# Two series of scans made one sequence; for one of sixteen states GpSimd makes the input product in SBUF and ScalarE the decay in PSUM

**Profile.** One profiled execution on the slowest core, in us unless ns is written; L12 is line 12 of the kernel. 1 busy time (PEld: TensorE's weight loads), 2 busy tenths in 40 slices (PEclk: granted clock), 3 DMA queues, 4 the chain that ended last, 5 costly groups with the idle time before them and its releaser, 6 DMA issues. The chain is left out here.

```text
span 4272.6 us, 40154 instructions
## 1 busy us (share of the span) xinstructions
PE 3495.8 (82%) x9266; PEld 1356.6 (32%) x9424; DVE 3875.8 (91%) x2846; ACT 2245.2 (53%) x2692; POOL 3135.5 (73%) x1782
## 2 busy tenths in 40 slices
PE   3888888886788888888888878888878888886888
PEld 1333333332233333333333333333333333332222
DVE  3999999995799999999999999999999999996555
ACT  2333333332655665556665556665556665554655
POOL 3888888885688888888888888888888888883000
PEclk9999999998899999999999999999999999998999
DMA  5555555543455544455554555544555545542232
GB/s 151 169 174 172 170 166 172 170 161 105 145 171 165 172 164 163 167 169 168 170 164 164 167 169 168 168 166 164 168 167 170 167 165 166 168 160 103 98 128 88
DMA packets 250038, 677.73 MB, mean 159 GB/s; under 512 B 55840, under 2 KB 74016, under 8 KB 249856
## 3 DMA queue, kind: packets, MB, share of 16 engines
q1 hardware_dynamic: 249984, 677.10, 47.9%
HBM read 620.69 MB, written 22.74 MB: 151 GB/s over the span
## 5 line engine op out<-in xcount | busy, mean ns | idle before, releaser
L592 POOL TENSOR_TENSOR prod<-hst,c_sb 128x1024 f32<-128x1024 f32 x1024 | 2416.1, 2360 | 637.2 <-DVE hst L1337 608.1
L1337 DVE TENSOR_TENSOR_SCAN hst<-dA,psum 128x1024 f32<-128x1024 f32 x1024 | 2340.1, 2285 | 86.0 <-DVE psum L1326 27.5
L1045 PE MATMUL psum<-prod,ident 128*128 128x512 f32 x4096 | 1995.5, 611 | 3.2 <-POOL prod L592 3.1
L1326 DVE TENSOR_TENSOR psum<-dtu,psum 128x1024 f32<-128x1024 f32 x1024 | 1236.8, 1208 | 6.7 <-PE psum L1035 3.6
L1035 PE MATMUL psum<-bcp,select 128*128 128x512 bf16 x1890 | 595.1, 390 | 620.0 <-DVE hst L1337 588.2
L732 ACT ACTIVATE dA<-dt,wpost 128x1024 f32<-128x1024 f32 x768 | 872.7, 1143 | 433.6 <-DVE hst L1337 422.1
L1045 PEld LDWEIGHTS psum<-prod,ident 128*128 128x128 f32 x4096 | 799.2, 195 | 672.2 <-issue 519.7
L1035 PEld LDWEIGHTS psum<-bcp,select 128*128 128x128 bf16 x2048 | 140.2, 97 | 1397.4 <-DVE hst L1337 1284.9
L1065 PE MATMUL psum<-xin,wpre 128*128 128x512 f32 (+1 forms) x960 | 398.9, 622 | 29.7 <-DMA xin<-R 23.6
L773 ACT ACTIVATE raw<-psum 128x512 f32<-128x512 f32 x128 | 75.8, 594 | 488.4 <-PE psum L1065 488.4
L1457 DVE TENSOR_TENSOR hid<-hid,gbc 128x1024 f32<-128x1024 f32 x128 | 152.7, 1221 | 118.3 <-ACT hid L983 118.1
(11 more groups left out here) (154 smaller groups left out, 2230.6 us busy)
## 6 DMA issues: line engine op xcount, KB each, us to landing
c_sb<-bc_rows SPq DMA_DIRECT2D x1024, 512.0 KB, 3.7
gbc<-gate_rows SPq DMA_DIRECT2D x64, 512.0 KB, 7.5
xin<-stage SPq DMA_DIRECT2D x192, 128.0 KB, 3.7
wpre<-wall_dram_m SPq DMA_DIRECT2D x48, 322.0 KB, 4.1
xin<-R SPq DMA_DIRECT2D x64, 128.0 KB, 3.4
bc_rows<-rows SPq DMA_DIRECT2D x64, 128.0 KB, 3.6
wpre<-wall_dram_m SPq DMA_DIRECT2D x16, 386.0 KB, 4.2
b_parts<-b_parts SPq DMA_DIRECT2D x64, 96.0 KB, 3.7
```

The lines of the kernel that those rows point to most:

```text
L592: nc.gpsimd.tensor_tensor(prod[g_par(s)][:], hst[s % 4][:], c_sb[s % 4][:], ALU.mult).then_inc(ph.prod, 1)
L1045: i = nc.tensor.matmul(ypsum[:, h, :], ident[:], prod[g_par(s)][:, h * HL:(h + 1) * HL], start=(s == 0), stop=(s == NS - 1))
L1326: nc.vector.tensor_tensor(bbc_flat[g_par(s)], dtu[q.par][:], bbc_flat[g_par(s)], ALU.mult).then_inc(ph.dbu, 1)
L1337: nc.vector.tensor_tensor_scan(hst[s % 4][:], dA[s % 4 if m1_kind else q.par][:], bbc_flat[g_par(s)], 0.0, ALU.mult, ALU.add).then_inc(ph. ...
```

**Timings so far.**

| what | value |
|---|---|
| median of three runs | 4273.42 us |
| the profiled execution's own time | 4274.45 us |
| its span | 4272.6 us |
| VectorE (DVE) busy | 3875.8 us, 91% |
| TensorE (PE) busy | 3495.8 us, 82% |
| GpSimd (POOL) busy | 3135.5 us, 73% |
| ScalarE (ACT) busy | 2245.2 us, 53% |
| VectorE busy from 1300 to 3700 us | 2335.76 of 2400 us |
| mean granted TensorE clock | 0.963 |

**Computes.**

```python
x = x + mamba2_twice(_gn(x))                   # two layers, 128 inner channels, 16 states
t = _to_tokens(x)
t = t + mamba_six_times(_ln_t(t))              # six layers, 128 inner channels, 16 states
t = t + expert_ffn(_ln_t(t))                   # 8 experts, top 2
# in every one of the 8 layers, for every image and step:
dt = softplus(...)
h = exp(dt * A) * h + (dt * u) * B_t           # 16 states a channel
y_t = einsum('bds,bs->bd', h, C_t)             # then + D u, times silu(z), projected out
```

**Patch.** The two series become one sequence of 64 items for every engine; the part between them (adding x, centring, scaling) is spread over slots of items 10 to 20, with the adds moved from VectorE to GpSimd. For state 8 of each sequence TensorE spreads no row of B; a DMA does it into SBUF, GpSimd makes the product with dt*u there, and ScalarE writes the decay into the PSUM buffer that is then free. The cubic of the step size is computed by ScalarE (Square, Identity) and GpSimd (product), Ln goes to PSUM, and VectorE takes the minimum alone; two calls a sequence replace four.

```diff
+N_ALL, FIRST1 = (N_M2 + N_M1) * B, N_M2 * B
+MID_IN, MID_MEAN, MID_VAR, MID_OUT = FIRST1 - B + 2, FIRST1 - B + 3, FIRST1 - B + 4, FIRST1 - B + 5
...
+def posts(m):
+
+    return m.n + FIRST1 if m.m1 else 2 * m.n
+
+
+def decays(m):
+
+    return (NS - 1) * m.n + -(NS - 2) * FIRST1 if m.m1 else m.n
...
+    last_plain = MID_IN - MID_IN % 2
+    first_plain = MID_OUT + B + (MID_OUT + B) % 2
+    one(0)
+    one(1)
+    looped(2, last_plain, "m2")
+    for n in range(last_plain, first_plain):
+        one(n)
+    looped(first_plain, N_ALL - 2, "m1")
+    one(N_ALL - 2)
+    one(N_ALL - 1)
...
+OWN = 8
+
+
+def fed(q, s):
+
+    return (NS - 1) * q.n + s + 1 - (1 if s > OWN else 0)
...
+            def load_own(q):
+
+                sp.wait_ge(ph.bc_rows, 16 * (q.n + 1))
+                carry_wait(sp, passed)
+                wait(sp, ph.own_b, q.n)
+                sp.dma_start(b_row[:], bc_dram[q.par][OWN:OWN + 1, :].broadcast_to([P, L])).then_inc(ph.b_row, 16)
...
+                def own_input(q):
+
+                    pool.wait_ge(ph.b_row, 16 * (q.n + 1))
+                    nc.gpsimd.tensor_tensor(own_in[:], dtu[q.par][:], b_row[:], ALU.mult).then_inc(ph.own_b, 1)
...
+                def cubic(m, h):
+
+                    cols = slice(h * HL, (h + 1) * HL)
+                    pool.wait_ge(ph.poly_in, 4 * m.n + 2 * h + 2)
+                    nc.gpsimd.tensor_tensor(absx[:, cols], absx[:, cols], expx[:, cols], ALU.mult).then_inc(ph.cubic, 1)
+
                 def step(m, h):
 
                     cols = slice(h * HL, (h + 1) * HL)
-                    pool.wait_ge(ph.poly, 4 * m.n + 2 * h + 2)
+                    pool.wait_ge(ph.poly, 2 * m.n + h + 1)
...
+                in_slot = 6
+                cubic_slots = (7, 8)
...
+                        if s == 4:
+                            own_input(q)
+                        if left > 0 and s in cubic_slots:
+                            cubic(q + 1, cubic_slots.index(s))
...
+                def own_decay(q):
+
+                    o = V_A + (OWN if q.m1 else 0)
+                    a = wpost[q.par][:, o:o + 1]
+                    act.wait_ge(ph.scan, NS * q.n + OWN - 1)
+                    nc.scalar.activation(bbc_flat[g_par(OWN)], dt[q.par][:], ACT.Exp, scale=a).then_inc(ph.own_a, 1)
...
                 def log_parts(m, s):
 
                     if s in (8, 9):
-                        cols = slice((s - 8) * HL, (s - 7) * HL)
+                        h = s - 8
+                        cols = slice(h * HL, (h + 1) * HL)
                         act.wait_ge(ph.pre_ev, U * m.n + s - 1)
                         nc.scalar.activation(expx[:, cols], absx[:, cols], ACT.Exp, scale=-1.0).then_inc(ph.ex, 1)
-                        if s == 8:
-                            wait(act, ph.poly, 4 * (m.n - 1) + 4)
-                            act.wait_ge(ph.ex, 2 * m.n + 1)
-                            nc.scalar.activation(qbank, expx[:, cols], ACT.Square, bias=half_b).then_inc(ph.poly_in, 1)
+                        act.wait_ge(ph.ex, 2 * m.n + h + 1)
+                        nc.scalar.activation(absx[:, cols], expx[:, cols], ACT.Square, bias=half_b, scale=SERIES).then_inc(ph.poly_in, 1)
+                        act.wait_ge(ph.poly_in, 4 * m.n + 2 * h + 1)
+                        nc.scalar.activation(absx[:, cols], absx[:, cols], ACT.Identity, bias=rest_c).then_inc(ph.poly_in, 1)
                     if s in (10, 11):
                         h = s - 10
                         cols = slice(h * HL, (h + 1) * HL)
                         act.wait_ge(ph.ex, 2 * m.n + h + 1)
-                        wait(act, ph.dt, 2 * m.n)
-                        nc.scalar.activation(logs[:, cols], expx[:, cols], ACT.Ln, bias=one_c).then_inc(ph.ln, 1)
-                        if s == 11:
-                            act.wait_ge(ph.poly, 4 * m.n + 2)
-                            nc.scalar.activation(qbank, expx[:, cols], ACT.Square, bias=half_b).then_inc(ph.poly_in, 1)
+                        act.wait_ge(ph.pre_ev, U * (m.n + 1))
+                        wait(act, ph.poly, 2 * m.n + h)
+                        nc.scalar.activation(qbank, expx[:, cols], ACT.Ln, bias=one_c).then_inc(ph.ln, 1)
...
+                def mid_square(b):
+
+                    act.wait_ge(mid_xc, b + 1)
+                    nc.scalar.activation(msq[:], xc[b % 2][:], ACT.Square).then_inc(mid_sq, 1)
+
+                def mid_power(b):
+
+                    act.wait_ge(mid_var, b + 1)
+                    wait(act, mid_out, b)
+                    nc.scalar.activation(mrs[:], qbank, ACT.Ln, bias=eps_c).then_inc(mid_ln, 1)
+                    act.wait_ge(mid_ln, b + 1)
+                    nc.scalar.activation(mrs[:], mrs[:], ACT.Exp, scale=-0.5).then_inc(mid_rs, 1)
...
+                        if not q.m1 and s == OWN - 2:
+                            own_decay(q)
...
+                            if h == 0 and s + 1 < NS and s + 1 != OWN:
                                 spread_b(q, s + 1)
-                            elif h == 0 and left > 0:
+                            elif h == 0 and s + 1 == NS and left > 0:
...
                 def states(q, s):
 
                     g = NS * q.n + s
-                    if m1_kind:
-                        dve.wait_ge(ph.da, g + 1)
+                    if s == OWN:
+                        dve.wait_ge(ph.own_a, q.n + 1)
+                        dve.wait_ge(ph.own_b, q.n + 1)
+                        wait(dve, ph.prod, g - 3)
+                        nc.vector.tensor_tensor_scan(hst[s % 4][:], bbc_flat[g_par(s)], own_in[:], 0.0, ALU.mult, ALU.add).then_inc(ph.scan, 1)
+                        return
...
-                def step_size(m, j):
-
-                    h, j = divmod(j, 2)
+                def log_part(m, h):
+
                     cols = slice(h * HL, (h + 1) * HL)
-                    ex, ln = expx[:, cols], logs[:, cols]
-                    if j == 0:
-                        dve.wait_ge(ph.ex, 2 * m.n + h + 1)
-                        dve.wait_ge(ph.poly_in, 2 * m.n + h + 1)
-                        nc.vector.scalar_tensor_tensor(out=qbank, in0=qbank, scalar=REST, in1=ex, op0=ALU.add, op1=ALU.mult).then_inc(ph.poly, 1)
-                    if j == 1:
-                        dve.wait_ge(ph.poly, 4 * m.n + 2 * h + 1)
-                        dve.wait_ge(ph.ln, 2 * m.n + h + 1)
-                        nc.vector.scalar_tensor_tensor(out=ln, in0=qbank, scalar=1.0 / 3.0, in1=ln, op0=ALU.mult, op1=ALU.min).then_inc(ph.poly, 1)
-
-                mid_steps = {11: 1, 12: 3}
-                end_steps = {10: 0, 11: 2}
+                    dve.wait_ge(ph.cubic, 2 * m.n + h + 1)
+                    dve.wait_ge(ph.ln, 2 * m.n + h + 1)
+                    wait(dve, ph.dt, 2 * m.n)
+                    nc.vector.tensor_tensor(logs[:, cols], absx[:, cols], qbank, ALU.min).then_inc(ph.poly, 1)
+
+                def mid_centre(b):
+
+                    dve.wait_ge(mid_mean, b + 1)
+                    wait(dve, mid_out, b - 1)
+                    nc.vector.tensor_tensor(xc[b % 2][:], xm[b % 2][:], pbank, ALU.subtract).then_inc(mid_xc, 1)
+
+                log_slots = (10, 11)
 
                 def body(q, first, left):
                     if first:
-                        for j in range(4):
-                            step_size(q, j)
+                        for h in range(2):
+                            log_part(q, h)
                     for s in range(NS):
-                        input_term(q, s)
-                        if left > 0 and s in mid_steps:
-                            step_size(q + 1, mid_steps[s])
+                        if s != OWN:
+                            input_term(q, s)
+                        if left > 0 and s in log_slots:
+                            log_part(q + 1, log_slots.index(s))
...
+                        if s == 14 and q.image_in(MID_MEAN) is not None:
+                            mid_centre(q.image_in(MID_MEAN))
```

More of the change, by code:

```diff
@@ L57, in __init__, with image_in, over_scans, one @@
         self.image = self.n % B
-        self.layer = self.n // B
+        self.kind = kind if k is not None else ("m2" if c < FIRST1 else "m1")
+        self.m1 = self.kind == "m1"
+        self.layer = self.n // B + (-N_M2 if self.m1 else 0)
+        self.since = self.n + -FIRST1
     def __add__(self, d):
[L61 to L81, removed]
+        return Item(self.k, self.c + d, self.kind)
+    def image_in(self, start):
+        b = -1 if self.k is not None else self.c - start
+        return b if 0 <= b < B else None
+def posts(m):
+    return m.n + FIRST1 if m.m1 else 2 * m.n
+def decays(m):
+    return (NS - 1) * m.n + -(NS - 2) * FIRST1 if m.m1 else m.n
+def over_scans(eng, body):
+    def one(n):
+        body(Item(None, n), n == 0, min(2, N_ALL - 1 - n))
+    def looped(start, stop, kind):
+        with eng.Fori(0, (stop - start) // 2) as k:
+            for c in (start, start + 1):
+                body(Item(k, c, kind), False, 2)
```

(188 more changed lines are left out.)

253 lines of the change are left out of this document (123 added, 130 removed).

**Estimate beforehand.** VectorE was taken to bound the kernel while sequences are scanned. 4273 us less 79 for the break and 22 for the first series gave 4172 us; allowing for a shorter wait, 4165 us was predicted, range 4085 to 4210.

**Outcome.** Change in run time: +0.24%.

| kernel | median, us | VectorE busy, us | ScalarE | GpSimd |
|---|---|---|---|---|
| before | 4275.25 (11 runs, 4270.52 to 4276.38) | 3875.8 | 2245.2 | 3135.5 |
| after | 4285.35 (11 runs, 4282.71 to 4285.89) | 3719.1 | 2400.1 | 3434.7 |

The ratio is 1.0024, with a 95% interval of 1.0015 to 1.0033: the change makes the kernel slower by 10 us, a quarter of a per cent but clear of the noise, although VectorE executes 157 us less. The forecast was 4165 us.

A forecast was written before the change was run, and what follows sets the result against it.

The forecast's parts named there:

- The break between the series: VectorE between the two series: the 87 us break goes, about 8 us replaces it, so about 79 us come back.
- The wait in the second series: VectorE waits about 2.4 us for ScalarE's logarithm in each of 48 sequences, as much as the change saved there.
- The first series: In its 16 sequences VectorE waits about 1.1 us for the logarithm, table load included; each keeps 1.4 us, 22 us.
- The forecast's way to the slower side: GpSimd's in-order queue, waiting for ScalarE's squares, holds back scans by 4 us a sequence: about 4430 us; slower 0.06.
- The chances: Whole kernel against the one before: faster 0.92, same 0.02, slower 0.06.

**Why the prediction was wrong.**

It said 4165 us and faster; it was 4285.35 us against 4275.25 us.

**The main cause.** The new step size makes ScalarE's list ahead of the logarithm longer and wants the logarithm one state sooner. VectorE then waited for it in every item, 201 us in all, more than the 157 us of VectorE work that the change takes away. With the old step size put back, and all else of the change kept, the kernel took 4151.35 us; with the new one kept and its two minimum operations one state later, 4184.21 us. Against the two series made one and nothing else (4191.35 us), the new step size added 63 us, the other way of making state 8 (product on GpSimd, decay in PSUM) took off 40 us, and both together added 94 us: 71 us more than the two apart (63 - 40 = 23). The waits account for it: 131 us with the new step size and state 8 as before, 201 us with both. State 8 brings VectorE to the minimum 0.8 us sooner in an item, while the logarithm ends within 0.15 us of where it did without it; what VectorE saves ahead of this wait, it waits.

**The break between the series** (87 us without scan work, less about 8 for what replaces it) was to give 79 us; the merge alone measured 83 us. Right.

**The wait in the second series** was seen, with its place and its cause, but its size was low. It was forecast at 2.4 us and just paid for by 2.5 us of saved work. Measured was 2.87 us: the logarithm ended 13.3 us after the scan of state 6 and not 12.7, since one Square and two Identity lengthened the list by 2.3 us (forecast 1.9) and Abs came 0.2 us later. VectorE also came 0.17 us later than said, and 0.09 us pass from the logarithm's end to the minimum's start. 0.5 us over 48 items is 24 us.

**The price of the waits themselves** was missing from the sum, a term put at nothing. The change counts three semaphores by 15 an item and others by 16, so a looped item needs more register values, and in 9 more states the wait for the product sits on a register instruction ahead of the scan: 3.60 instead of 3.50 us a state, 0.9 us an item. Counting by 16 again gave 27 us. With the old step size, where nothing waits for the logarithm, an item took 57.92 us, which is 58.31 - 1.30 for the product + 0.91. With the wait this makes an item of the second series 59.68 us in place of the 58.3 us forecast (58.31 - 1.30 for the product - 1.20 for the step size + 2.97 at the minimum, its 0.1 us of handover with it, + 0.90 = 59.68). All 48 items, among them six that are written out beside the middle part and cost up to 2.7 us more than before, took 64.5 us more; forecast was nothing.

**The first series** was forecast 22 us faster. Against the merge alone it was 25 us slower (from the first scan of the first series to the first of the second, 947.3 against 922.2 us). The step that failed is the wait there, 1.1 us in the sum and 3.25 us in the looped items. VectorE was where the count for the second series puts it, 10.4 us after the scan of state 6, but the logarithm ended 13.5 us after that scan, where a wait of 1.1 us leaves 11.5. The price of the waits came on top: counting by 16 again took 0.6 us off such an item. Abs started 4.3 us after the scan, and from there it was 9.2 us to the logarithm's end; the forecast doesn't give these parts, so which of them it had too short stays open. It also overlooked that the decay in PSUM needs the Exp table between two Silus, two more table loads of 1.28 us each, but this isn't what failed: without this decay and its loads the logarithm ended 36.79 us after the item's first scan, with them 36.92, and the wait was there without them too, 2.3 us. They fall into time that ScalarE had spent waiting for TensorE. The Trainium skill, ScalarE: Activation LUTs, section What ACT_TABLE_LOAD costs, gives 1283 ns for a load and about 1380 ns of drain with it. The trace agrees on the load; of a drain it shows nothing, as the activation before one load ends at 359.40, the load starts at 359.50 and the Silu at 360.79, 1.29 us after it, and the measurement decides.

**The forecast's way to the slower side**, GpSimd falling behind, was not what happened: in the full change no scan waited for a product of GpSimd, and VectorE waited 2.7 us in all for its dt*u. With all of GpSimd's work kept and the minimum one state later the kernel was 101 us faster. GpSimd matters only once the wait is gone. With the minimum later, an item of the second series stayed at 57.95 us, and taking the 0.1 us a state away as well changed nothing (4183.43 against 4184.21 us); GpSimd was then busy 92% of the time (1100 of 1200 us).

**The chances** gave 0.06 to slower. The upper end of the range, 4210 us, lay 38 us above the sum, which is 0.6 us an item; the second series missed by 1.4 us a looped item and the first by 3.1 (59.3 us, where 57.6 - 1.4 = 56.2 was forecast). Both terms rested on a list of ScalarE laid out by estimate, and the range left no more than that for an error in it.

**What to carry to other kernels.**

When work is taken from the bounding engine by giving another a longer list, look at the operation that joins the two, and at what state the result is wanted now: here one place earlier cost 3.5 us of slack, and moving it back by one place gave 101 us. Work saved ahead of such a wait is worth nothing: state 8 gave 40 us without the wait, and with it the kernel was 31 us slower for having it (4285.35 against 4254.01 us). Whether a longer list ends later depends on where the new work stands: three operations behind the first Abs moved the logarithm by 2.3 us, two table loads in idle time ahead of it by 0.13 us. In a loop, keep the semaphores that one instruction waits for on the same count, so that no register has to be worked out between a wait and the instruction it is for; count twice at the place that is left out. That gave 27 us while VectorE's list set the pace of the states, and nothing (4183.43 against 4184.21 us) once it didn't.

**What the runs showed of the hardware that was not expected.**

- A register instruction between two VectorE operations costs 0.1 us if it carries the wait for the first, and nothing if the second carries it. The scans stood 3.60 us apart where an instruction of the one kind stood between, 12 distances of an item; with 13 more of the other kind they stood 3.50 us apart, as with none. The Trainium skill, Perfetto Trace Analysis, section Identifying Dependency Chains, says that an instruction that waits for several engines may have further instructions with waits put ahead of it; the built program of this kernel agrees, and the trace shows their price.
- The releaser that a row names can be wrong by one step: the minimum waited 2.87 us "for GpSimd", whose result was 4.57 us old; ScalarE's logarithm had ended 0.09 us earlier.
- A scan with its decays in PSUM and its inputs in SBUF takes 2.26 to 2.27 us (64 of them), against 2.29 us with its decays in SBUF and its inputs in PSUM.
